# Moving one positions tile and one turned-maxima tile to idle PSUM banks in a windowed-attention block

## The chip, the cores and the metric

The kernel runs on one core of one Trainium2 chip. The metric is the device time of one execution in microseconds (us). Engines are named as in the profile: PE is TensorE, DVE is VectorE, ACT is ScalarE, POOL is GpSimd, SP is SyncE, which here only issues DMAs.

## The reference

An attention block over 8 images of 32 x 32 tokens with 384 channels: LayerNorm, attention in 14 x 14 windows (the image padded to 42 x 42) with 12 heads of 32 channels and decomposed relative positions, projection, residual, LayerNorm, a GELU MLP of width 1536, residual.

```python
h = layernorm(x, n1_w, n1_b)
win, pad_hw = window_partition(h, WS)                  # 9 windows of 14 x 14 an image
qkv = win.reshape(bw, N, DIM) @ qkv_w + qkv_b
attn = jnp.einsum('bqc,bkc->bqk', q * scale, k)
rel_h = jnp.einsum('bhwc,hkc->bhwk', r_q, Rh)          # query times relative rows
rel_w = jnp.einsum('bhwc,wkc->bhwk', r_q, Rw)
attn = softmax(attn + rel_h[..., None] + rel_w[..., None, :])
x = shortcut + window_unpartition(attn @ v) @ proj_w + proj_b
return x + gelu(layernorm(x, n2_w, n2_b) @ lin1_w + lin1_b) @ lin2_w + lin2_b
```

## The kernel before

The program has a setup, a first stage (LayerNorm and attention, up to about 1280 us) and a second stage (projection and MLP). The change lies in the first stage alone. Each engine has a program of its own, written out by hand, and semaphores tie them together; nothing is reordered.

The first stage goes through 8 images and, in each, through 3 groups of 4 heads: the opening (g = 0), middle (g = 1) and third group (g = 2). A group is two pairs of heads, n = 2g (the even pair) and n = 2g + 1 (the odd pair). `first` (line 378) works on the even pair and at the same time projects the next group; `second` (line 419) works on the odd pair, and in the middle group it also turns and normalises the next image. The last group of the last image projects nothing, so 23 groups of 24 have a next group.

In `first` PE runs, in this order: the projections q0 and q1 of the next group (9 matmuls each, the scores of the even pair's first window between those of q1), positions T0, scores, positions T4, v0 and v1 with the other scores between them, T1, the turned maxima M of the even pair, T2, T3, the first scores of the odd pair, k0 and k1 with more of these, and then the columns (scores once more, transposed, for the softmax) and the values. A positions tile Tk (line 251) is the product of the next group's queries with the table of relative positions for two tiles of tokens: six matmuls into one bank of PSUM. T0 to T3 cover the four whole windows, T4 the rest.

PSUM has eight banks in four pairs: `pa` for projections, positions, turned tiles and maxima; `ps` for scores; `pt` for columns; `po` for values. `pa` is used in a fixed order that a list gives (lines 44 to 68): each use takes the other bank, and `fill` waits until the use two places before it has been evacuated. ACT evacuates positions (`t_out`, line 499), v (`v_out`) and maxima (`max_out`, line 510), in the same order as PE fills; q and k are copied by ACT (`q_k`, line 483) and then their low part is made by DVE (`q_k_lo`, line 675), which frees the bank. The banks of `pt` are in use from the first columns of a pair to its last exps.

A chain of DMAs hangs on the positions. SP stores T0 and T1 together, then T2 and T3 (`keep`, line 905; `windows_out`, line 182, two DMAs a half), reads them back shifted (`windows_in`, line 191); PE turns them (`turn_rel`, line 282), DVE splits them into RT (`rel_out`, lines 695 and 697) and SP places them in Xs (`place_rel`, line 903), where the scores of the next pairs read them (line 302). SP's queue issues in this order in a group: `place_q` and `place_rel` of the odd pair, `keep`, the sums of the softmax, `windows_in`, the rows of the odd pair's maxima, the store of the heads, `place_q` and `place_rel` of the next even pair. POOL's queue: keys of the odd pair, values, in the opening group the load of the next image, `rest_out` of T4, the rows of the even pair's maxima (line 171), the read of the rest, the spread of the softmax sums (line 800, which waits for `windows_in`), in the middle group `rstd` of the next image, then keys of the next even pair. DVE divides (line 725) once the spread has landed, and in the middle group it normalises the next image (line 640) after `rstd` and ahead of RT.

Of the kernel before, what the change touches and what calls it, by code (L numbers as in the profile page):

```python
# [19 lines left out]
G = NH // 4  # L20
# [10 lines left out]
NC = CUT - NR  # L31
# [11 lines left out]

BEFORE_MAX = ["q0", "q1", "T0", "T4", "v0", "v1", "T1"]
AFTER_MAX = ["T2", "T3", "k0", "k1"]
QK = ("q0", "q1", "k0", "k1")
# [5 lines left out]
def pa_uses(last):  # L52


    uses = []
    for g in range(G):
        a, b = 2 * g, 2 * g + 1
        more = g < G - 1 or not last
        uses += [(a, u) for u in BEFORE_MAX] if more else []
        uses += [(a, "M")]  # L60
        uses += [(a, u) for u in AFTER_MAX] if more else []
        uses += [(b, "M")]
        uses += [(b, u) for u in R_USES + V_USES] if more else []
        uses += [(b, u) for u in LN_USES] if g == 1 and not last else []
    return {u: k for k, u in enumerate(uses)}


START_USES = ["q0", "q1", "T0", "T4", "T1", "T2", "T3", "k0", "k1", "v0", "v1"]
PROLOGUE_USES = LN_USES + START_USES + V_USES + R_USES
# [58 lines left out]
def stage1(nc, ctx, dram, t):  # L128
# [5 lines left out]
    s_pa = [sem("pa0_full"), sem("pa1_full")]  # L134
    s_pf = [sem("pa0_evacuated"), sem("pa1_evacuated")]
    s_hi, s_ht = sem("h_hi"), sem("h_split")
    s_tw, s_twp, s_rr, s_rrp = (sem(k) for k in ("t_windows_stored", "t_rest_stored", "rel_windows_read", "rel_rest_read"))
# [72 lines left out]
    def _(pe):  # L210
# [40 lines left out]
        def positions(D, k, n, uses):  # L251


            use = uses(n, f"T{k}")
            bank = fill(use)
            for j in range(2 * k, 2 * k + 2):
                at = TROW * (j % 2)
                for a, b in ((0, 0), (0, 1), (1, 0)):
                    mm = pe.matmul(bank[0:ROWS[j], at:at + TROW], Q[:, D % 2, a, AT[j]:AT[j] + ROWS[j]], RB[:, b, :],
                                   start=(a, b) == (0, 0), stop=a == 1)  # L260
            mm.then_inc(s_pa[use[0]], 1)

# [49 lines left out]
        def turn_max(i, n, uses):  # L312

            use = uses(n, "M")
            bank = fill(use)
            pe.wait_ge(s_red, 12 * (6 * i + n + 1))
            pe.transpose(bank[0:20, 0:128], Mx[:, n % 2, :], ident[:, :]).then_inc(s_pa[use[0]], 1)

        def columns(i, n, u):
# [3 lines left out]
            if u == 0:  # L323
                pe.wait_ge(s_md[z], 64 * (3 * i + n // 2 + 1))
            wait(pe, s_exp, 12 * (6 * i + n) + u - 1)
            bank = pt[:, u % 2]
# [51 lines left out]
        def first(i, g, last, uses):  # L378
# [5 lines left out]
            if more:  # L384
# [3 lines left out]
                positions(D, 0, n, uses)  # L388
                scores(i, n, range(1, 2))
                positions(D, 4, n, uses)  # L390
                qkv(ni, ng, n, "v0", uses, lambda k: scores(i, n, range(2 + k, 3 + k)))
                qkv(ni, ng, n, "v1", uses, lambda k: scores(i, n, range(5, 6)) if k == 0 else None)
                positions(D, 1, n, uses)
                turn_max(i, n, uses)
                for k in (2, 3):
                    positions(D, k, n, uses)
                scores(i, n + 1, range(1))
# [53 lines left out]
        for name in START_USES:  # L451
            if name[0] == "T":
                positions(0, int(name[1]), 4, start)
            else:
                qkv(0, 0, 4, name, start)
        for k in range(3):
            turn_v(k, 5, start)
# [9 lines left out]
    def _(act):  # L467
# [30 lines left out]

        def t_out(k, n, uses):

            use = uses(n, f"T{k}")
            bank = full(use)
            if k < 4:
                act.copy(TSW[0:HALF, :, 2 * k:2 * k + 2, :],
                         bank[0:HALF, 0:2 * TROW].rearrange("p (t h n) -> p h t n", t=2, h=2)).then_inc(s_pf[use[0]], 1)
            else:
                act.copy(TSR[0:NR, 0, :], bank[0:NR, 0:TROW])
                act.copy(TSR[0:NC, 1, :], bank[0:NC, TROW:2 * TROW]).then_inc(s_pf[use[0]], 1)

        def max_out(i, n, uses):  # L510

            use = uses(n, "M")
            bank = full(use)
            wait(act, s_md[1 - n % 2], 64 * (3 * i + (n + 1) // 2))
            act.activation(M2[:, :], bank[0:20, 0:128], ACT.Copy, scale=-1.0).then_inc(s_pf[use[0]], 1)

# [37 lines left out]
        def projected(i, g, n, name, uses):  # L554
            if name[0] == "T":
                t_out(int(name[1]), n, uses)
            elif name[0] == "v":
                v_out(i, g, n, name, uses)
            else:
                q_k(i, g, n, name, uses)  # L560
# [221 lines left out]
    def _(pool):  # L782
# [51 lines left out]
        def group(i, g, first, last, uses):  # L834
# [9 lines left out]
            if more:  # L844
                rest_out(ni, ng, uses(n, "T4"))
            use = uses(n, "M")
            waits(pool, (s_pf[use[0]], use[1] + 1))
            max_rows(pool, n)
# [32 lines left out]
    def _(sp):  # L881
# [23 lines left out]
        def keep(i, g, n, uses):  # L905

            for k in range(2):
                evacuated(uses(n, f"T{2 * k + 1}"))
                windows_out(sp, g, k)

# [575 lines left out]
```

## Time and profile before

| | |
|---|---|
| median of 3 runs | 2253.36 us (2248.19 to 2256.72) |
| the profiled execution | 2253.67 us, span 2251.6 us |
| PE busy | 2060.2 us, 91% |
| DVE, ACT, POOL busy | 50%, 33%, 28% |
| mean granted PE clock | 0.965 |

The span is from the first to the last instruction in the profile; what the device time has beyond it lies around the program. Busy time is the union of an engine's instructions. A wait is idle time of an engine, put down to what ended it. In a timeline a row is a run of like instructions, its start and its length in us, and in brackets the idle time ahead of it and what ended that. The granted clock is a share of full speed: 1.00 is 2.4 GHz, 0.5 is 1.2 GHz.

### The profile page before, as it was taken

The numbers are of one execution on the slowest core, as the hardware profiler recorded it, in microseconds if no ns is written. First come the engines' busy times: TensorE is split into PE (matmuls) and PEld (weight loads), VectorE is DVE, ScalarE is ACT, GpSimd is POOL, SyncE is SP. The second block draws the span as 40 slices with busy tenths as digits, with TensorE's granted clock in tenths as the row PEclk, the third lists the DMA queues.
The fourth block names the chain that finished last, engine by engine and source line by source line (L and its number), as shares of the span: only waits on it lengthen the run. The fifth ranks groups of instructions, "written<-read, shape, count | busy, mean of one in ns | idle before, by whom it ended". The sixth has DMA issues, their size and how long they took to land. (4 is left out here: it accounts for less than half of the span.)

```text
span 2251.6 us, 35344 instructions
## 1 busy us (share of the span) xinstructions
PE 2060.2 (91%) x13536; PEld 1738.9 (77%) x13536; DVE 1134.7 (50%) x2326; ACT 751.9 (33%) x1637; POOL 624.3 (28%) x965
## 2 busy tenths in 40 slices
PE   3799899899999999999998469999999999999999
PEld 2677777777777777777776359999999999999998
DVE  5355454454554545545534165555555555555553
ACT  4245444443554444444543231111111111111111
POOL 1432434334434343343233121111111111111110
PEclk9899999999999999999999679999999999999999
DMA  2655756757557666575567241111111111101000
GB/s 81 132 119 122 162 129 144 158 120 154 133 132 167 137 146 152 122 155 131 127 147 153 83 141 42 43 42 43 42 42 42 42 42 33 34 34 38 28 29 29
DMA packets 150987, 216.80 MB, mean 96 GB/s; under 512 B 79543, under 2 KB 110755, under 8 KB 150856
## 3 DMA queue, kind: packets, MB, share of 16 engines
q1 hardware_dynamic: 100728, 132.69, 22.5%
q0 software_dynamic: 50128, 82.34, 17.5%
q8 instruction: 84, 1.38, 0.3%
q14 instruction: 47, 0.39, 0.1%
HBM read 69.64 MB, written 46.79 MB: 52 GB/s over the span
## 5 line engine op out<-in xcount | busy, mean ns | idle before, releaser
L1169 PE MATMUL pY<-W,Hd 128*128 128x384 f32 x2304 | 408.7, 335 | 0.0
L1169 PEld LDWEIGHTS pY<-W,Hd 128*128 128x128 f32 x2304 | 399.9, 188 | 1.2
L1156 PE MATMUL pH<-h2T,W 128*128 128x512 f32 x1728 | 396.9, 391 | 3.7 <-DVE h2T L1261 3.7
L1156 PEld LDWEIGHTS pH<-h2T,W 128*128 128x128 f32 x1728 | 325.4, 189 | 71.4 <-issue 4.1
L237 PE MATMUL pa<-hT,Wqkv 128*128 128x512 f32 x1296 | 369.7, 411 | 2.1 <-DVE hT L654 1.6
L714 DVE TENSOR_REDUCE Mx<-ps 98x2 f32<-98x392 f32 (+2 forms) x576 | 276.6, 521 | 163.8 <-PE ps L302 135.7
L237 PEld LDWEIGHTS pa<-hT,Wqkv 128*128 128x128 f32 x1296 | 228.2, 195 | 40.1 <-issue 5.4
L1205 ACT ACTIVATE GH<-pH,lb 128x512 f32<-128x512 f32 x192 | 132.5, 690 | 374.3 <-PE pH L1156 367.9
L346 PE MATMUL pt<-Xs,Ks 128*98 128x196 f32 (+2 forms) x1920 | 242.6, 270 | 0.0
L532 ACT ACTIVATE P<-pt 98x392 f32<-98x392 f32 x384 | 170.4, 492 | 180.7 <-PE pt L346 179.2
L346 PEld LDWEIGHTS pt<-Xs,Ks 128*98 128x98 f32 (+2 forms) x1920 | 206.6, 174 | 30.4 <-ACT P L532 17.4
L372 PE MATMUL po<-P,V 98*33 98x196 f32 (+2 forms) x1920 | 199.4, 330 | 0.0
L1269 DVE CAST Hd<-GH 128x512 fp32r<-128x512 f32 x192 | 102.1, 532 | 137.6 <-ACT GH L1205 137.3
L302 PE MATMUL ps<-Ks,Xs 127*98 127x196 f32 x768 | 126.6, 275 | 47.0 <-DMA Xs<-RT 42.7
L1307 POOL TENSOR_TENSOR X<-X,pb 128x384 f32<-128x384 f32 x64 | 79.8, 1279 | 316.2 <-DMA X<-in_x 292.9
L302 PEld LDWEIGHTS ps<-Ks,Xs 127*98 127x98 f32 x768 | 100.2, 175 | 85.9 <-issue 47.9
L1198 ACT ACTIVATE GH<-pX,n2b,n2w 128x512 f32<-128x512 f32 x48 | 35.8, 776 | 367.8 <-PE pX L1147 356.7
L1271 DVE TENSOR_TENSOR Hd<-GH,Hd 128x512 fp32r<-128x512 f32 x192 | 153.9, 801 | 6.6
L1135 PE MATMUL pX<-Wp,A 128*128 128x384 f32 x576 | 108.0, 346 | 33.7 <-DMA lb<-in_lin_b 30.1
L1135 PEld LDWEIGHTS pX<-Wp,A 128*128 128x128 f32 x576 | 105.0, 196 | 34.3 <-DMA lb<-in_lin_b 30.4
L372 PEld LDWEIGHTS po<-P,V 98*33 98x33 f32 (+2 forms) x1920 | 93.2, 112 | 46.0 <-ACT P L532 1.7
L204 POOL DMA_DIRECT2D TS<-positions_rest x192 | 111.4, 604 | 57.3 <-DMA positions_rest<-TS 55.0
(123 smaller groups left out, 2365.2 us busy)
## 6 DMA issues: line engine op xcount, KB each, us to landing
Ks<-K POOLq DMA_DIRECT2D x96, 256.0 KB, 5.1
Xs<-Q SPq DMA_DIRECT2D x96, 256.0 KB, 6.1
Xs<-RT SPq DMA_DIRECT2D x96, 224.0 KB
positions_windows<-TS SPq DMA_DIRECT2D x96, 165.4 KB
Ks<-K POOLq DMA_DIRECT2D x96, 128.0 KB, 6.1
AOn<-AOraw POOLq DMA_DIRECT2D x96, 128.0 KB, 6.6
R<-sums POOLq DMA_DIRECT2D x24, 512.0 KB, 8.4
heads_out<-AOn SPq DMA_DIRECT2D x24, 512.0 KB, 4.4
```

What stands on the lines that cost most here:

```text
L204: pool.dma_start(dst, src).then_inc(s_rrp, 16)
L237: mm = pe.matmul(bank[:, :], Wqkv[:, a, k, col], hT[:, b, k, tok], start=(k == 0 and (a, b) == (0, 0)), stop=(k == KB - 1 and a == 1))
L302: mm = pe.matmul(ps[0:HALF, e, 196 * d:196 * d + 196], Qe[:, AT[2 * w + d]:AT[2 * w + d] + HALF], Ke[:, 196 * w:196 * w + 196], start=True ...
L346: mm = pe.matmul(bank[0:rows, at:at + nq], lhs, Xs[:, z, e, q0:q0 + nq], start=a == 0, stop=a == 1)
L372: mm = pe.matmul(bank[64 * e:64 * e + HD + 1, at:at + nq], vals(e), p[0:rows, p0:p0 + nq], start=k == 0 and kind != "own", stop=k == len(p ...
L532: act.activation(p[0:HALF, 0:392], bank[0:HALF, 0:392], ACT.Exp).then_inc(s_exp, 1)
L714: dve.tensor_reduce(dst, src, AX.X, ALU.max).then_inc(s_red, 1)
L1135: mm = pe.matmul(bank[:, 0:DIM], A[:, a, k, 128 * j:128 * j + 128], Wp[:, b, k, :], start=(k == 0 and (a, b) == (0, 0)), stop=(k == G - 1 ...
L1156: mm = pe.matmul(pH[:, m % 2], W1[:, a, k, 128 * m:128 * m + 128], hT[:, b, k], start=(k == 0 and (a, b) == (0, 0)), stop=(k == KB - 1 and ...
L1169: mm = pe.matmul(pY[:, j, 0:DIM], Hd[:, a, m, 128 * j:128 * j + 128], W2[:, b, m], start=(m == 0 and (a, b) == (0, 0)), stop=(m == FB - 1 ...
L1205: act.activation(GF[:, m % 2, :], pH[:, m % 2], ACT.Gelu, bias=t["lb1"][:, m:m + 1]).then_inc(s_gelu, 1)
L1271: dve.tensor_tensor(Hd[:, 1, m], GF[:, m % 2], Hd[:, 0, m].bitcast(F32), ALU.subtract).then_inc(s_gl, 1)
```

## The change

T1 leaves `pa` and goes to bank 0 of `pt`, M of the even pair to bank 1. Both banks are idle from the exps of the pair before to the columns of the even pair. Each gets semaphores of its own: T1 waits until the last T1 was evacuated and the exps that read bank 0 are done, M until all exps of the pair before are done; the first columns wait for T1's copy, the second for M's. In PE's order T1 moves in front of T4 and T2 to T1's old place in front of M; ACT copies T1 right behind T0. The list of `pa` loses T1 and the even pair's M. `windows_out` of the first half now waits for T1's own semaphore. In the prologue T1 goes behind T0 in the same way.

```diff
-BEFORE_MAX = ["q0", "q1", "T0", "T4", "v0", "v1", "T1"]
-AFTER_MAX = ["T2", "T3", "k0", "k1"]
+BEFORE_MAX = ["q0", "q1", "T0", "T4", "v0", "v1", "T2"]
+AFTER_MAX = ["T3", "k0", "k1"]
...
-        uses += [(a, "M")]
...
-START_USES = ["q0", "q1", "T0", "T4", "T1", "T2", "T3", "k0", "k1", "v0", "v1"]
+START_USES = ["q0", "q1", "T0", "T4", "T2", "T3", "k0", "k1", "v0", "v1"]
...
         def positions(D, k, n, uses):
-            use = uses(n, f"T{k}")
-            bank = fill(use)
+            if k == 1:
+                wait(pe, s_t1f, D)
+                bank, full = pt[:, 0], s_t1
+            else:
+                use = uses(n, f"T{k}")
+                bank, full = fill(use), s_pa[use[0]]
...
         def turn_max(i, n, uses):
-            use = uses(n, "M")
-            bank = fill(use)
+            if n % 2:
+                use = uses(n, "M")
+                bank, full = fill(use), s_pa[use[0]]
+            else:
+                wait(pe, s_exp, 12 * (6 * i + n))
+                bank, full = pt[:, 1], s_m
...
             if u == 0:
                 pe.wait_ge(s_md[z], 64 * (3 * i + n // 2 + 1))
+                pe.wait_ge(s_t1f, min(3 * i + n // 2 + 2, G * B))
+            if u == 1:
+                pe.wait_ge(s_mf, 3 * i + n // 2 + 1)
...
                 scores(i, n, range(1, 2))
+                wait(pe, s_exp, 12 * (6 * i + n) - 1)
+                positions(D, 1, n, uses)
                 positions(D, 4, n, uses)
...
-                positions(D, 1, n, uses)
+                positions(D, 2, n, uses)
                 turn_max(i, n, uses)
-                for k in (2, 3):
-                    positions(D, k, n, uses)
+                positions(D, 3, n, uses)
...
@@ ACT: t_out takes bank 0 of pt for T1, max_out bank 1 for the even pair @@
-                t_out(int(name[1]), n, uses)
+                t_out(3 * i + g, int(name[1]), n, uses)
+                if name == "T0":
+                    t_out(3 * i + g, 1, n, uses)
...
@@ POOL: rows of the even pair's maxima @@
-            use = uses(n, "M")
-            waits(pool, (s_pf[use[0]], use[1] + 1))
+            waits(pool, (s_mf, 3 * i + g + 1))
...
@@ SP @@
         def keep(i, g, n, uses):
-            for k in range(2):
-                evacuated(uses(n, f"T{2 * k + 1}"))
-                windows_out(sp, g, k)
+            sp.wait_ge(s_t1f, 3 * i + g + 1)
+            windows_out(sp, g, 0)
+            evacuated(uses(n, "T3"))
+            windows_out(sp, g, 1)
```

## Rows read from the trace of the kernel before

**Rows 1.** Waits of PE: line, releaser: us in total, times, longest us

```profile
PE ps L302 <- DMA Xs<-RT: 42.7, 14, 7.4
...
PE pa L282 <- DVE RT L697: 14.5, 7, 3.0
PE pa L259 <- DVE Q L685: 13.6, 22, 1.0
...
PE pa L269 <- DVE V L668: 5.4, 3, 3.5
PE pa L317 <- ACT VT L496: 4.0, 23, 0.2
...
PE pa L259 <- ACT TS L504: 3.6, 23, 0.2
```

**Rows 2.** Timeline of PE in a third group: start, length, instructions, [idle before]

```profile
343.34 0.75 PE L259 MATMUL pa<-RB,Q 128*98 128x216 f32 x6
343.93 0.53 PE L302 MATMUL ps<-Ks,Xs 127*98 127x196 f32 x4
345.07 0.89 PE L259 MATMUL pa<-RB,Q 128*112 128x216 f32 x6 [0.61 <-DVE Q L685]
...
351.89 0.77 PE L259 MATMUL pa<-RB,Q 128*98 128x216 f32 x6
352.83 0.28 PE L317 MATMUL pa<-ident,Mx 128*20 128x128 f32 x1 [0.17 <-ACT VT L496]
353.26 1.44 PE L259 MATMUL pa<-RB,Q 128*98 128x216 f32 x12 [0.16 <-ACT TS L504]
354.54 0.53 PE L302 MATMUL ps<-Ks,Xs 127*98 127x196 f32 x4
354.91 0.89 PE L237 MATMUL pa<-hT,Wqkv 128*128 128x512 f32 x3
```

**Rows 3.** Timeline of ACT in the same group, behind v1

```profile
352.09 0.69 ACT L496 ACTIVATE VT<-pa,qkvb 128x512 f32<-128x512 f32 x1 [2.26 <-PE pa L237]
```

**Rows 4.** Timeline of PE: scores that wait for Xs<-RT

```profile
133.71 0.58 PE L302 MATMUL ps<-Ks,Xs 127*98 127x196 f32 x4 [1.93 <-DMA Xs<-RT]
...
252.74 0.95 PE L302 MATMUL ps<-Ks,Xs 127*98 127x196 f32 x4 [5.21 <-DMA Xs<-RT]
...
1049.73 0.57 PE L302 MATMUL ps<-Ks,Xs 127*98 127x196 f32 x4 [1.14 <-DMA Xs<-RT]
...
1228.63 0.58 PE L302 MATMUL ps<-Ks,Xs 127*98 127x196 f32 x4 [1.78 <-DMA Xs<-RT]
```

**Rows 5.** Timeline of all engines in a middle group

```profile
298.50 3.55 SPq L182 DMA_DIRECT2D positions_windows<-TS  x4
...
306.70 0.83 SPq L191 DMA_DIRECT2D TS<-positions_windows  x2
...
312.02 0.69 POOL L800 DMA_DIRECT2D R<-sums  x1 [6.18 <-DMA TS<-positions_windows]
...
315.04 3.99 DVE L640 TENSOR_SCALAR X<-X,MV,RS 98x384 f32<-98x384 f32 x10 [5.68 <-POOL RS L787]
...
320.15 0.65 PE L282 MATMUL pa<-ident,TS 112*112 112x112 f32 x2 [2.90 <-DVE RT L697]
```

**Rows 6.** Waits of POOL

```profile
POOL R L800 <- DMA TS<-positions_windows: 95.2, 22, 6.7
```

**Rows 7.** Six stretches behind RT: length, busy (count) by engine, granted clock, DMA

```profile
165.88:186.25 20.37, 19.56 (x151) 14.92 (x151) 11.08 (x28) 11.61 (x27) 4.05 (x9) 0.76 0.56 130
...
620.45:636.51 16.06, 15.26 (x151) 11.68 (x151) 11.05 (x28) 11.29 (x27) 4.06 (x9) 1.00 0.71 163
...
sum 107.63, PE 102.80 PEld 78.13 DVE 66.01 ACT 68.69 POOL 22.63; mean PE 17.13 PEld 13.02 DVE 11.00 ACT 11.45 POOL 3.77
```

**Rows 8.** DMA issues (KB each), and one stretch with its DMA share and GB/s

```profile
positions_windows<-TS SPq DMA_DIRECT2D x96, 165.4 KB
...
384.00:398.00 14.00, 13.20 (x78) 10.83 (x78) 7.10 (x14) 4.86 (x12) 10.88 (x19) 1.00 0.98 181
```

More of the change, by code:

```diff
@@ L135, in stage1 @@
     s_pf = [sem("pa0_evacuated"), sem("pa1_evacuated")]
+    s_t1, s_t1f, s_m, s_mf = (sem(k) for k in ("t1_full", "t1_evacuated", "first_maxima_full", "first_maxima_evacuated"))
     s_hi, s_ht = sem("h_hi"), sem("h_split")
@@ L260, in positions @@
                                    start=(a, b) == (0, 0), stop=a == 1)
-            mm.then_inc(s_pa[use[0]], 1)
+            mm.then_inc(full, 1)
         def turn_v(k, n, uses):
@@ L312, in turn_max @@
         def turn_max(i, n, uses):
-            use = uses(n, "M")
-            bank = fill(use)
+            if n % 2:
[4 more added lines that the diff above has]
+                bank, full = pt[:, 1], s_m
             pe.wait_ge(s_red, 12 * (6 * i + n + 1))
-            pe.transpose(bank[0:20, 0:128], Mx[:, n % 2, :], ident[:, :]).then_inc(s_pa[use[0]], 1)
+            pe.transpose(bank[0:20, 0:128], Mx[:, n % 2, :], ident[:, :]).then_inc(full, 1)
         def columns(i, n, u):
@@ L455, in _ @@
                 qkv(0, 0, 4, name, start)
+            if name == "T0":
+                positions(0, 1, 4, start)
         for k in range(3):
@@ L497, in v_out, with t_out @@
                            bias=t["qkvb"][:, 6 + g:7 + g]).then_inc(s_pf[use[0]], 1)
-        def t_out(k, n, uses):
-            use = uses(n, f"T{k}")
-            bank = full(use)
+        def t_out(D, k, n, uses):
+            if k == 1:
+                act.wait_ge(s_t1, D + 1)
+                bank, free = pt[:, 0], s_t1f
+            else:
+                use = uses(n, f"T{k}")
+                bank, free = full(use), s_pf[use[0]]
             if k < 4:
                 act.copy(TSW[0:HALF, :, 2 * k:2 * k + 2, :],
-                         bank[0:HALF, 0:2 * TROW].rearrange("p (t h n) -> p h t n", t=2, h=2)).then_inc(s_pf[use[0]], 1)
+                         bank[0:HALF, 0:2 * TROW].rearrange("p (t h n) -> p h t n", t=2, h=2)).then_inc(free, 1)
             else:
                 act.copy(TSR[0:NR, 0, :], bank[0:NR, 0:TROW])
-                act.copy(TSR[0:NC, 1, :], bank[0:NC, TROW:2 * TROW]).then_inc(s_pf[use[0]], 1)
+                act.copy(TSR[0:NC, 1, :], bank[0:NC, TROW:2 * TROW]).then_inc(free, 1)
         def max_out(i, n, uses):
-            use = uses(n, "M")
-            bank = full(use)
+            if n % 2:
+                use = uses(n, "M")
+                bank, free = full(use), s_pf[use[0]]
+            else:
+                act.wait_ge(s_m, 3 * i + n // 2 + 1)
+                bank, free = pt[:, 1], s_mf
             wait(act, s_md[1 - n % 2], 64 * (3 * i + (n + 1) // 2))
-            act.activation(M2[:, :], bank[0:20, 0:128], ACT.Copy, scale=-1.0).then_inc(s_pf[use[0]], 1)
+            act.activation(M2[:, :], bank[0:20, 0:128], ACT.Copy, scale=-1.0).then_inc(free, 1)
         def pads(N):
@@ L555, in projected @@
             if name[0] == "T":
-                t_out(int(name[1]), n, uses)
+                t_out(3 * i + g, int(name[1]), n, uses)
+                if name == "T0":
+                    t_out(3 * i + g, 1, n, uses)
             elif name[0] == "v":
@@ L845, in group @@
                 rest_out(ni, ng, uses(n, "T4"))
-            use = uses(n, "M")
-            waits(pool, (s_pf[use[0]], use[1] + 1))
+            waits(pool, (s_mf, 3 * i + g + 1))
             max_rows(pool, n)
```

## The prediction

> **What bounds the kernel now.** I read the page first (busy shares, slices), then TensorE's waits, then TensorE's timeline over one group, last the timelines of the queues that release it. TensorE is busy 91% of the span, so only the time in which it stands still, or runs at its lower clock, can be won; its matmuls are the same after the change. Its waits [rows 1] fall into two kinds. Three are small and come in nearly every one of the 23 groups that project a next group: T4's matmuls wait for VectorE's low half of q1 (13.6 us, 22 times), the even pair's turned maxima for ScalarE's copy of v1 (4.0 us, 23 times), T2 for the copy of T1 (3.6 us, 23 times). These are waits for a free bank of `pa`: each use waits until the use two places before it is evacuated. The others are long and rarer: scores on the DMA Xs<-RT (42.7 us, 14 times), the third transpose of the relative positions on RT (14.5 us, 7 times), the last transpose of v (5.4 us, 3 times). The reader should see that the change touches the first kind directly, and the second only through the times at which DMAs start.
>
> **The change, part by part.**
>
> *T1 in front of T4.* In the timeline [rows 2] T0 starts at 343.34 and the scores behind it at 343.93: six positions matmuls take 0.59 us of TensorE's pace. Four scores take 0.37 us (354.54 to 354.91), so TensorE could go on at 344.30; T4 starts at 345.07, when q1's bank is free. That is 0.77 us lost. T1 needs no bank of `pa` now; it fills 0.59 us of the hole. T4 keeps its moment, because VectorE's release does not move, and so does all up to the end of v1.
>
> *T2, maxima, T3 behind v1.* Before: T1 at 351.89, the maxima at 352.83 after v1's copy, T2 and T3 from 353.26, the next scores at 354.54: 2.65 us. After: T2 at 351.89 in T1's place (it needs v0's bank, as T1 did), the maxima right behind it at about 352.5 in their own bank, T3 waiting for v1's copy as the maxima did, so at 352.83; one T of the pair in 353.26 to 354.54 takes 0.64, so the scores come at 353.47. That is **1.07 us earlier per group**. The copy of v1 [rows 3] starts at 352.09 and lies ahead of all moved copies on ScalarE, so it does not move. The copy of the maxima stays about where it was, now behind T2's copy instead of T1's; POOL's rows of maxima therefore start as before, while the columns that read them come up to 1.07 us sooner.
>
> *Waits added.* Each group has three more semaphore waits on TensorE's queue (T1 and the maxima trade one for one, T1 has one more for the exps, columns two). Behind them stand all later matmuls, but what they ask for (the exps of the pair before, T1's copy, the maxima's copy) is done long before. The nearest rows are the scores, which carry a wait in front of each bank and run on without idle time [rows 2]: zero. The other end is one matmul's place, 0.59/6 = 0.10 us each: 3 x 0.10 x 23 = 7 us. I take zero.
>
> *What swallows the gain.* The odd pair's scores, right behind T3, wait in 7 of the 23 groups for Xs<-RT (first and last of them 5.21 and 1.14 us [rows 4]), six of these in groups that start an image, where the next image is loaded. That DMA is issued at the start of the group, which the change does not move, so these groups gain nothing. The other two such groups gain 2 x 1.07 = 2.1 us. The seven third groups show no wait: 7 x 1.07 = 7.5. Of the eight middle groups one waits already; the landing in the other seven is not in any row, each gains 0 to 1.07, and I take half: 3.7. **Sum 13.3 us**, between 9.6 and 17.1 (the seven at nothing, or whole).
>
> *The store of T0 and T1.* `windows_out` for the first half now waits for T1's copy alone and leaves some 7 us earlier, when SP's queue is past `place_rel`. Before, its two DMAs are issued right ahead of the second half's two: four from 298.50, landed at 306.70, 8.2 us [rows 5]. The second half is issued half of 3.55 later, at 300.3, and lands 6.4 us after that. If the four share a rate, two take 4.1 us and land 2.3 sooner; if latency sets it, nothing is won. I take 1.4, a little above the middle. With T3's own 1.07 the windows are back 2.5 us earlier. On this hangs a chain [rows 5]: windows read back, POOL's spread of the sums at 312.02, rstd, normalise at 315.04, and RT, for which TensorE waits 2.90 us at 320.15. POOL's spread waits for the windows 22 times [rows 6]. The six middle groups with a LayerNorm hold 13.9 of the 14.5 us on RT [rows 1]; TensorE arrives there 0.54 us earlier on average, the release comes 2.5 earlier, so each wait loses up to 1.96: **11 us**.
>
> *The lower clock.* After those waits TensorE runs for a while at half clock. The same work, from the waiting transpose to the next q0, takes 20.37 us at a granted 0.76 in the first image and 16.06 us at 1.00 in the fourth; the six add up to 107.63 [rows 7], so 107.63 - 6 x 16.06 = 11.3 us go to the clock. With waits under 1 us I count on **10** of it (bounds 0 and 11.3).
>
> *Smaller terms.* Five even-pair scores wait 7.3 us in all (the first 1.93, the last 1.78 [rows 4]) on place_rel behind the divide, which waits for the same spread; as the odd pair's wait takes most of it back, 2.5. The v waits [rows 1], same chain: 2.8. The prologue, a serial chain up to the longest wait of 7.4 [rows 1]: T4's wait filled 0.6 and the store 1.4, so 2. Against: odd-pair waits grown by 1.07 that bring the lower clock once more, 1.5; the store amid the load of the next image, 3 (below).
>
> **The sum:** 13.3 + 11 + 10 + 2.5 + 2.8 + 2 - 1.5 - 3 = 37 us. The profiled execution took 2253.67 us (span 2251.6), 0.3 above the median, so 2253.67 - 37 = **2216 us**.
>
> **A row against a rule.** From 384 to 398 us, in an opening group, DMA engines are 0.98 busy at 181 GB/s [rows 8]. The early store, 2 x 165.4 KB, enters just there, behind Xs<-RT in SP's queue; it takes 339 KB / 181 GB/s = 1.9 us of the engines. If it queues behind, Xs<-RT lands as before; if it shares, Xs<-RT lands up to 1.9 us later. I take 3 us over seven groups, a quarter of that. The Trainium skill, "DMA: Bandwidth & Descriptors", section "Issuing engines are not separate DMA queues", says that DMAs of all issuing engines interleave on the same 16 engines, which speaks for the dearer end; its section "Two DMAs through the same engine are not ordered" has descriptors of one queue on one engine start in order, which speaks for the cheaper. By the first rule alone the sum would be 37 - 10 = 27.
>
> **Rivals.**
> 1. *The chain does not shorten* (the store's landing is bound by latency, not by what is queued ahead). The RT waits lose only what T3 gains less what TensorE gains, 6 x 0.5 = 3, the clock nothing: 13 + 3 = 16 less 3, so 2240. Against it: 8.2 us for four DMAs against 3.55 of issue.
> 2. *Everything before a DMA wait is swallowed*: middle and third groups meet Xs<-RT or the maxima rows as the opening ones do. Only the RT waits move, and these little: 2250. Against: no third group waits now.
> 3. *The transfers move up with their chain.* The even pair's Xs<-RT leaves 1.4 us sooner, frees SP's queue for the odd pair's, and the 23.8 us of odd-pair waits shrink by about 1.4 in each of 13 groups: 18 more, 2198.
> 4. *Slower:* the early store shares the engines with Xs<-RT in all 15 opening and middle groups, 1.9 us each, 28 us, and brings the lower clock in the seven middle groups, 1.5 each, 10. With only the third groups' 7.5 gained and RT unmoved: 2253.67 + 38 - 7.5 = 2284. It decides from 1.3 us of delay per group (15 x 1.3 = 11.3 + 7.5). Against it: the order within SP's queue.
>
> **How the numbers follow.** Forecast 0.52, rival 1 0.17, rival 2 0.09, rival 3 0.17, rival 4 0.05. The forecast's own ends: waits dear (7), DMA at 1.9 (10) and half the clock term (5) against everything whole, 2238 to 2205. The range reaches into rivals 3 and 1: **2194 to 2243**. Half a per cent, 11 us, is about what this kernel's measurement can tell: faster needs under 2242. Rival 1 lies at that edge and gives two thirds to faster: 0.52 + 0.17 + 0.11 = 0.80; same 0.06 + 0.09 = 0.15; slower 0.05.
>
> **What would show it.** TensorE's waits on VT and TS gone or under 0.1 us each, the wait of T4 at most 0.2; T3 starting where the maxima started; TensorE's pace from the end of v1 to the odd pair's scores 1.6 us in third groups; the opening groups' Xs<-RT waits about 1 us longer, their sum near 31 instead of 23.8. Two stores on SP some 7 us ahead of the other two, and the windows read back 5.0 us after the second half's issue, not 6.4. RT waits under 4 us in all, with a granted clock of 1.00 behind them. The forecast is wrong if RT waits stay while the store leaves early, or if third groups begin to wait for Xs<-RT.

## The result and the profile after

| | before | changed |
|---|---|---|
| median (4 runs each) | 2253.14 us (2248.19 to 2256.72) | 2220.59 us (2215.51 to 2224.12) |
| the profiled execution | 2253.67 us, span 2251.6 us | 2224.12 us, span 2222.2 us |
| PE busy | 2060.2 us, 91% | 2051.2 us, 92% |
| mean granted PE clock | 0.965 | 0.966 |

The ratio is 0.9855, with a 95% interval of 0.9824 to 0.9886: faster, by 32.6 us between the medians, 4.4 us short of the 37 that the forecast summed up. Where the time went differs more from the forecast than the sum does.

TensorE's waits in the changed kernel (line, releaser: us in total, times, longest):

```profile
PE ps L307 <- DMA Xs<-RT: 57.0, 19, 8.7
...
PE pa L287 <- DVE RT L722: 5.1, 5, 1.6
...
PE pt L358 <- DMA Xs<-M: 1.3, 2, 0.9
...
PE pa L264 <- DVE Q L710: 0.4, 1, 0.4
```

Against [rows 1], one of T4's waits for q1 is left (0.4 us in all, before 13.6), the maxima's wait for v1 and T2's wait for T1 are gone (4.0 and 3.6 us), the waits for RT have fallen from 14.5 to 5.1, those of the v transposes for VectorE (5.4) are gone. New are two waits of the columns for the rows of the maxima (Xs<-M). The waits of the scores for Xs<-RT have risen from 42.7 to 57.0 us.

TensorE's timeline in the third group of the second image, the counterpart of [rows 2]:

```profile
332.21 0.75 PE L264 MATMUL pa<-RB,Q 128*98 128x216 f32 x6
...
333.17 0.77 PE L264 MATMUL pt<-RB,Q 128*98 128x216 f32 x6
333.94 0.89 PE L264 MATMUL pa<-RB,Q 128*112 128x216 f32 x6
...
340.80 0.76 PE L264 MATMUL pa<-RB,Q 128*98 128x216 f32 x6
341.40 0.27 PE L326 MATMUL pt<-ident,Mx 128*20 128x128 f32 x1
341.74 0.84 PE L264 MATMUL pa<-RB,Q 128*98 128x216 f32 x6
342.41 0.53 PE L307 MATMUL ps<-Ks,Xs 127*98 127x196 f32 x4
```

T1 (to `pt`) fills the hole ahead of T4. From T2 to the odd pair's scores it takes 342.41 - 340.80 = 1.61 us (before 2.65, forecast 1.58). From the even pair's first scores to the odd pair's the group takes 342.41 - 331.13 = 11.28 us; before, 354.54 - 342.26 = 12.28.

What became of these groups as wholes is worked out from the starts of TensorE's scores, last RT transposes and next projections in both timelines, summed over the groups of a kind, in us:

| | even to odd scores | to the last RT transpose | to the next projection | to the next scores | sum |
|---|---|---|---|---|---|
| 8 opening, before | 124.0 | 146.1 | 95.4 | 34.8 | 400.3 |
| changed | 122.8 | 152.6 | 95.1 | 33.1 | 403.6 |
| 8 middle, before | 100.7 | 153.5 | 137.4 | 25.1 | 416.8 |
| changed | 101.7 | 147.8 | 127.8 | 25.1 | 402.3 |
| 7 third, before | 86.1 | 121.7 | 92.8 | 26.4 | 327.0 |
| changed | 79.0 | 121.7 | 83.3 | 25.9 | 309.9 |

The opening groups lose 3.3 us, the middle groups gain 14.5, the third groups 17.1, the prologue 0.6 (first scores at 83.89 instead of 84.53): 28.9 of the 29.55 us between the two profiled executions. The second stage gains nothing.

The six stretches behind RT, which [rows 7] show before, and six of the opening groups, from the odd pair's scores to the last RT transpose, in the changed kernel (stretch: length, busy (count) of PE, PEld, DVE, ACT, POOL, granted clock, DMA share, GB/s):

```profile
163.41:180.87 17.46, 16.65 (x150) 12.83 (x151) 10.97 (x28) 11.37 (x27) 4.09 (x9) 0.91 0.68 152
311.50:327.55 16.05, 15.25 (x153) 11.67 (x151) 10.96 (x28) 11.91 (x29) 5.41 (x11) 1.00 0.76 169
...
sum 97.73, PE 92.90 PEld 71.20 DVE 65.25 ACT 69.22 POOL 28.75; mean PE 15.48 PEld 11.87 DVE 10.88 ACT 11.54 POOL 4.79
...
246.28:266.03 19.75, 19.75 (x144) 15.49 (x144) 9.43 (x18) 7.59 (x20) 5.55 (x10) 0.86 0.35 100
...
sum 117.79, PE 116.48 PEld 91.22 DVE 56.47 ACT 45.53 POOL 32.54; mean PE 19.41 PEld 15.20 DVE 9.41 ACT 7.59 POOL 5.42
```

The same six opening stretches, and the third groups from the last RT transpose to the next projection, in the kernel before:

```profile
252.74:272.02 19.28, 19.28 (x144) 15.29 (x144) 9.34 (x18) 7.61 (x20) 5.58 (x10) 0.88 0.32 86
...
sum 111.29, PE 111.06 PEld 87.18 DVE 56.07 ACT 45.63 POOL 32.68; mean PE 18.51 PEld 14.53 DVE 9.34 ACT 7.60 POOL 5.45
...
371.92:383.82 11.90, 11.90 (x122) 9.07 (x120) 4.04 (x11) 7.48 (x20) 4.54 (x9) 1.00 0.85 207
522.48:537.76 15.28, 13.49 (x122) 10.04 (x120) 3.89 (x11) 7.59 (x20) 4.56 (x9) 0.89 0.80 183
...
sum 92.80, PE 87.42 PEld 66.20 DVE 28.00 ACT 52.72 POOL 31.02; mean PE 12.49 PEld 9.46 DVE 4.00 ACT 7.53 POOL 4.43
```

Behind RT 107.63 - 97.73 = 9.9 us are won: five of the six run at a granted clock of 1.00. The six opening groups lose 117.79 - 111.29 = 6.5 at lower granted clocks (0.86 to 0.93, before 0.88 to 1.00). They stand behind more waiting for Xs<-RT (29.7 us over the eight, 22.7 before), but the loss does not follow the single wait: 389.97 comes behind 3.22 us of it and takes 19.63, 686.03 behind 5.74 and takes 19.16. In the third groups two of seven stretches (15.28 and 17.77 us against 11.9) waited for v and then ran at half clock for a while; in the changed kernel all seven take 11.9.

### The profile page after: what moved, and what is told of

It reads as the page before. It is cut to its first block and busy times, and to the rows that moved or that the text cites. A ratio compares the mean times of both kernels' runs of the same rounds, so it can differ in the third digit from the quotient of the medians.

```text
span 2222.2 us, 35413 instructions
## 1 busy us (share of the span) xinstructions
PE 2051.2 (92%) x13536; PEld 1734.9 (78%) x13536; DVE 1134.5 (51%) x2326; ACT 748.3 (34%) x1637; POOL 620.4 (28%) x965
## 3 DMA queue, kind: packets, MB, share of 16 engines
q1 hardware_dynamic: 100728, 132.69, 22.7%
## 5 line engine op out<-in xcount | busy, mean ns | idle before, releaser
L238 PE MATMUL pa<-hT,Wqkv 128*128 128x512 f32 x1296 | 377.4, 417 | 2.1 <-DVE hT L679 1.6
L238 PEld LDWEIGHTS pa<-hT,Wqkv 128*128 128x128 f32 x1296 | 233.1, 199 | 40.6 <-issue 5.4
L358 PE MATMUL pt<-Xs,Ks 128*98 128x196 f32 (+2 forms) x1920 | 236.6, 266 | 1.3 <-DMA Xs<-M 1.3
L358 PEld LDWEIGHTS pt<-Xs,Ks 128*98 128x98 f32 (+2 forms) x1920 | 200.9, 169 | 31.2 <-ACT P L555 15.9
L384 PE MATMUL po<-P,V 98*33 98x196 f32 (+2 forms) x1920 | 193.9, 323 | 0.0
```

The costliest lines, as they stand in the source:

```text
L238: mm = pe.matmul(bank[:, :], Wqkv[:, a, k, col], hT[:, b, k, tok], start=(k == 0 and (a, b) == (0, 0)), stop=(k == KB - 1 and a == 1))
L358: mm = pe.matmul(bank[0:rows, at:at + nq], lhs, Xs[:, z, e, q0:q0 + nq], start=a == 0, stop=a == 1)
L384: mm = pe.matmul(bank[64 * e:64 * e + HD + 1, at:at + nq], vals(e), p[0:rows, p0:p0 + nq], start=k == 0 and kind != "own", stop=k == len(p ...
```

## The experiments

Three accounts stand against each other. Account A is the prediction's: what TensorE saves in a group is won wherever no DMA ends a wait behind it, and the early store of T0 and T1 adds its part through the windows' return; its rival B has the early store cost time amid other transfers. Account C has the store decide, and TensorE's own saving given back. Account D, formed after the first four runs, has the spread of the softmax sums and the next keys meet among the DMAs. Account E, formed after the first eight, has one figure for all of it: the distance between the windows' return and TensorE's arrival at the last RT transpose.

**The store alone held back.** Banks and order of the changed kernel; SP holds the first half's store back until T3 is out. That is later than in the kernel before, where the first half leaves as soon as T1 is copied.

```diff
             sp.wait_ge(s_t1f, 3 * i + g + 1)
-            windows_out(sp, g, 0)
             evacuated(uses(n, "T3"))
+            windows_out(sp, g, 0)
             windows_out(sp, g, 1)
```

> The changed kernel with one line moved: SyncE stores the first half of the positions (T0, T1) only after T3 has been copied, right ahead of the second half, as the kernel before does. All else as changed. Theory A (the early store shortens the chain behind the second half and costs the scores' DMA nothing): the windows come back 0.7 us later after the second half's issue than in the changed kernel (about 6.1 us in middle groups, not 5.4), TensorE's waits on RT rise from 5.1 to 8 to 10 us, the odd pair's waits for Xs<-RT stay at 38.5 us give or take 4, and the kernel takes 3 to 8 us more than the changed one. Theory B (the early store shares the DMA engines with Xs<-RT and is what lengthened the odd pair's waits in the changed kernel from 23.8 to 38.5 us): those waits fall to 31 us or less, and the kernel takes the same or up to 6 us less than the changed one.

2301.73 us, ratio 1.0216 (1.0183 to 1.0250): slower than the kernel before by 49 us, though TensorE keeps its gain (even to odd scores 344.55 to 355.85 in the second image's third group, 11.30). Both A and B missed it by far. B's waits came as it said (the odd pairs' for Xs<-RT fall from 38.8 to 23.0 us), its time did not. TensorE's waits:

```profile
PE pa L274 <- DVE V L693: 42.8, 12, 5.5
PE ps L307 <- DMA Xs<-RT: 40.5, 14, 8.7
...
PE pa L287 <- DVE RT L722: 23.6, 7, 4.2
```

The v transposes wait 42.8 us (5.4 before). How late the store is shows in the second image's third group. Before (ScalarE's copy of T1, SP's store, the copies of T2 and T3, SP's read):

```profile
352.69 0.52 ACT L504 COPY TS<-pa 98x432 f32<-98x432 f32 x1
353.24 3.55 SPq L182 DMA_DIRECT2D positions_windows<-TS  x4
354.15 1.12 ACT L504 COPY TS<-pa 98x432 f32<-98x432 f32 x2 [0.73 <-PE pa L259]
...
361.64 0.83 SPq L191 DMA_DIRECT2D TS<-positions_windows  x2
```

In this run (the copy of T3 and the store; the read is the first row of the next list):

```profile
356.05 0.52 ACT L523 COPY TS<-pa 98x432 f32<-98x432 f32 x1 [0.34 <-PE pa L264]
...
356.64 3.12 SPq L183 DMA_DIRECT2D positions_windows<-TS  x4
```

Before, the store starts 2.0 us ahead of the end of T3's copy (353.24 against 355.27) and the read follows that end by 6.4. Here the store starts 0.07 behind it (356.64 against 356.57), and the read follows by 9.0. The medians of the seven third groups, from the end of T3's copy to the read, are 8.4 us here, 6.2 before and 5.5 in the changed kernel. From the odd pair's first scores to the last RT transpose TensorE takes 17.4 us (median) in all three. So less time is left between read and transpose because the store is late, and not because TensorE is faster; the changed order with a store as early as before was not run.

The same group shows what follows. The timeline behind the second image's third group, in this run (the last row but one is VectorE's division by the sums, the last the v transpose that waits for it):

```profile
365.60 0.83 SPq L192 DMA_DIRECT2D TS<-positions_windows  x2
...
369.67 0.68 POOL L825 DMA_DIRECT2D R<-sums  x1 [7.02 <-DMA TS<-positions_windows]
...
373.26 0.56 POOL L850 DMA_DIRECT2D Ks<-K  x1 [2.91 <-PE pt L358]
...
373.54 0.42 PE L287 MATMUL pa<-ident,TS 112*112 112x112 f32 x2
...
383.01 1.23 DVE L750 TENSOR_TENSOR AOn<-AOn,R 128x1024 f32<-128x1024 f32 x1 [8.16 <-DMA R<-sums]
384.95 0.67 PE L274 MATMUL pa<-ident,VT 128*112 128x128 f32 x2 [5.50 <-DVE V L693]
```

and in the changed kernel:

```profile
348.55 1.13 SPq L192 DMA_DIRECT2D TS<-positions_windows  x2
...
352.94 0.68 POOL L825 DMA_DIRECT2D R<-sums  x1 [3.73 <-DMA TS<-positions_windows]
...
359.52 0.56 POOL L850 DMA_DIRECT2D Ks<-K  x1 [5.89 <-PE pt L358]
...
359.79 0.42 PE L287 MATMUL pa<-ident,TS 112*112 112x112 f32 x2
...
361.84 1.23 DVE L750 TENSOR_TENSOR AOn<-AOn,R 128x1024 f32<-128x1024 f32 x1 [0.74 <-DMA R<-sums]
```

POOL issues the spread of the sums when the windows have been read back, and the next pair's keys when TensorE's columns are done. The keys follow 6.6 us behind the spread in the changed kernel, and the sums are there 8.9 us after their issue (352.94 to 361.84). With the late store they follow 3.6 us behind, and the sums take 13.3 us (369.67 to 383.01). The median time to landing, over all 24 spreads, is 11.2 us here, 8.4 before, 8.3 in the changed kernel. Within this run, the 18 spreads that keys follow within 4.5 us land after 8.2 to 13.5 us (median 11.5), the four whose keys come 8.2 us or more behind after 7.7 to 9.1. Behind the sums come the division, the evacuation of v on the same engine, and TensorE. The third groups' stretch up to the next projection, in this run:

```profile
373.54:392.81 19.27, 13.77 (x123) 10.32 (x121) 3.98 (x11) 7.59 (x20) 4.57 (x9) 0.82 0.68 147
...
sum 127.24, PE 100.32 PEld 74.88 DVE 27.86 ACT 53.66 POOL 31.93; mean PE 14.33 PEld 10.70 DVE 3.98 ACT 7.67 POOL 4.56
```

127.2 instead of 83.3 us: 43.9 of the 78.2 us between this profiled execution (2302.31) and the changed one's, for the same work at a granted 0.81 to 0.89 and with waits. With the store this late the changed kernel loses all that it had won, and more. What its early store is worth against the store of before can't be read from this run.

**T1 alone.** T1 in its new bank and place, the maxima back in `pa` with their old semaphores.

```diff
+        uses += [(a, "M")]
         uses += [(a, u) for u in AFTER_MAX] if more else []
...
-            if n % 2:
-                use = uses(n, "M")
-                bank, full = fill(use), s_pa[use[0]]
-            else:
-                wait(pe, s_exp, 12 * (6 * i + n))
-                bank, full = pt[:, 1], s_m
+            use = uses(n, "M")
+            bank, full = fill(use), s_pa[use[0]]
```

> T1 alone is moved: T1 in bank 0 of pt in front of T4, stored early, T2 in T1's old place; the even pair's maxima stay in pa between T2 and T3. Theory A: T1 fills 0.59 us of the hole ahead of T4, and behind v1 the maxima wait for v1's copy (0.17) and T3 for T2's copy (0.16) as before, so in third groups the even pair's first scores stand 11.7 us ahead of the odd pair's (12.30 before, 11.28 with the whole change); the kernel comes to about 60% of the whole gain, 2232 to 2238 us. Theory C (the gain is mainly the early store's, by its chain): the kernel keeps nearly the whole gain, 2220 to 2226 us.

2220.55 us, ratio 0.9864 (0.9836 to 0.9893): the whole gain of the change. Even to odd scores take 11.72 us in a third group, as expected, so 0.44 more than with the maxima's bank, in each group. TensorE's waits tell why nothing is lost by that:

```profile
PE ps L308 <- DMA Xs<-RT: 47.1, 15, 9.2
...
PE pa L288 <- DVE RT L713: 7.4, 7, 1.3
...
PE pa L323 <- ACT VT L506: 4.1, 23, 0.2
...
PE pa L265 <- ACT TS L518: 3.5, 23, 0.2
```

The bank waits of 4.1 and 3.5 us are there, and the wait for RT is 2.3 longer than in the changed kernel; Xs<-RT is 9.9 shorter (47.1 against 57.0). In these two executions the maxima's bank trades one for the other.

**The maxima alone.** T1 to T3 in `pa`, behind v1, stored as before; the maxima in their new bank. The diff is against the changed kernel, and T1's parts in the other engines and the prologue go back in the same way.

```diff
-BEFORE_MAX = ["q0", "q1", "T0", "T4", "v0", "v1", "T2"]
-AFTER_MAX = ["T3", "k0", "k1"]
+BEFORE_MAX = ["q0", "q1", "T0", "T4", "v0", "v1", "T1"]
+AFTER_MAX = ["T2", "T3", "k0", "k1"]
...
-                positions(D, 2, n, uses)
+                positions(D, 1, n, uses)
                 turn_max(i, n, uses)
-                positions(D, 3, n, uses)
+                for k in (2, 3):
+                    positions(D, k, n, uses)
```

> The even pair's maxima alone are moved: they go to bank 1 of pt; T1 stays in pa behind v1 and is stored late, the order T1, maxima, T2, T3 stays. Theory A: T4 waits 0.61 us as before, T2 waits for v1's copy where the maxima did, T3 no longer waits; third groups come to 11.85 us from the even pair's scores to the odd pair's (12.30 before); the kernel takes 2238 to 2247 us. Theory C (the early store is what counts): 2250 to 2254 us.

2253.98 us, ratio 1.0020 (0.9995 to 1.0045): no change that can be measured, though even to odd scores take 347.00 - 335.12 = 11.88 instead of 12.28 us. TensorE's waits:

```profile
PE ps L302 <- DMA Xs<-RT: 48.5, 16, 11.3
...
PE pa L282 <- DVE RT L707: 15.9, 8, 3.1
PE pa L259 <- DVE Q L695: 14.2, 23, 1.0
PE pa L269 <- DVE V L678: 9.0, 5, 4.2
```

Against [rows 1] the waits for ScalarE (7.6 us) are gone, and those for Xs<-RT, RT and v are 5.8, 1.4 and 3.6 longer. In the third groups 2.9 us are won up to the odd scores and 5.0 lost behind the last RT transpose (97.8 against 92.8). Over all 23 groups 13.3 us are won up to the odd scores and 10.6 lost behind them; the prologue, the same program in both, took 2.9 longer in this execution. So 0.4 us of TensorE's time in each of 23 groups, some 9 us, shows nowhere in the median, as C has it. The distance between the windows' return and the last RT transpose is shorter here than before (table below): the saving lies between the copies of T1 and T3, that is, behind the start of the store.

**The image's load moved.** Changed kernel; the next image but one is loaded in the third group instead of the next one in the opening group.

```diff
-            if g == 0 and not last:
+            if g == 0 and first:
                 load_x(i + 1)
+            if g == G - 1 and i + 2 < B:
+                use = uses(3, "L8")
+                waits(pool, (s_pf[use[0]], use[1] + 1))
+                load_x(i + 2)
```

> The changed kernel, with GpSimd's load of the next image moved from the opening group to the third group of the image before (images 2 to 7; the first such load stays). Theory A (the odd pair's waits in opening groups, 32.6 us in seven groups with lower clock behind them, are set by the load that shares the DMA engines with Xs<-RT, and not by the early store): the waits of the images that no longer load in the opening group fall under 1.5 us each; third groups, which had 2 us of slack, may wait up to 3 us each; the kernel takes 2185 to 2212 us. Theory B (the early store lengthens them): the waits stay above 3 us each in opening groups and the kernel stays within 5 us of the changed one.

2211.90 us, ratio 0.9827 (0.9798 to 0.9857). The odd pairs' waits for Xs<-RT fall from 29.7 to 3.4 us in the opening groups and rise from 0 to 19.3 in the third ones, where the load now is. The waits follow the load: it is the load that makes the opening groups wait. B, by which they stay above 3 us each, falls here; the time just meets A's 2185 to 2212.

**The keys held back.** POOL waits until the sums have landed before it places the next even pair's keys, so that the two can't meet; in the late-store kernel, the changed one, the one before and the moved-load one.

```diff
                 k1 = uses(n, "k1")
+                if g or not first:
+                    waits(pool, (s_r, 16 * (3 * pi + pg + 1)))
                 place_k(ni, 2 * ng, ((s_pf[k1[0]], k1[1] + 1),))
```

> The kernel with the late store (2301.7 us), and one wait more on GpSimd's queue: the keys of the next even pair (Ks<-K) are sent only after the spread sums (R<-sums) have landed. Theory D (in the late-store kernel TensorE, 1.07 us a group earlier, releases Ks<-K 3.6 to 4.5 us after the spread is issued instead of 6, the two share the DMA engines, the sums land after 10 to 13.5 us instead of 8, and through divide the turned v waits): every spread lands within 9 us, the wait of the turned v falls from 42.8 us to under 5, the kernel takes 2230 to 2255 us. Theory A as first put (1.07 us a group is won on TensorE wherever no DMA wait follows, and the late store only costs the 0.7 us of its chain): the sums' landing is not what costs, and the kernel stays above 2285 us.

> The changed kernel with the same wait: keys of the next even pair after the spread sums have landed. Theory D: in the changed kernel Ks<-K already follows the spread by 6.2 us or more, so the wait finds little to mend: 2214 to 2222 us, the same within the measurement; the spreads that took over 9 us come to 8 or so. If the keys now arrive too late for the even pair's scores, waits on Ks<-K or on Xs<-RT appear there and the kernel is slower by 5 us or more.

> The kernel before with the same wait. Theory D: three of its spreads land after 10.5 us or more and cost the waits of the turned v (5.4 us) with lower clock behind them (third groups: 92.8 us from the last transpose to q0, where seven undisturbed ones are 83.4): both go, 2238 to 2250 us. If the early store alone matters, and not the meeting of the two transfers, the kernel stays at 2250 to 2254 us.

> The changed kernel with the load of the next image in the third group (2211.9 us) and the same wait on the keys. Theory D: the one wait of the turned v (2.0 us) and the lower clock behind it go; 2203 to 2212 us. If the keys come too late for the even pair's scores, 2212 us or more.

| | without | with the wait | ratio to before |
|---|---|---|---|
| late store | 2301.73 | 2317.71 | 1.0266 (1.0235 to 1.0297) |
| changed | 2220.59 | 2246.88 | 0.9976 (0.9949 to 1.0003) |
| before | 2253.14 | 2290.62 | 1.0170 (1.0131 to 1.0208) |
| load moved | 2211.90 | 2238.98 | 0.9926 (0.9903 to 0.9949) |

All are slower. For the late-store kernel and the one before that is against account D; for the other two it is the branch that was put down for keys that come too late. TensorE's waits in the late-store kernel with the keys held back:

```profile
PE ps L307 <- DMA Xs<-RT: 81.2, 22, 9.3
...
PE pa L287 <- DVE RT L722: 27.5, 8, 4.2
...
PE pa L274 <- DVE V L693: 5.2, 8, 1.7
```

The link that was in question is confirmed: with the keys out of the way the sums land in 8.3 us (median, 11.2 without) and the v waits fall from 42.8 to 5.2 us, the third groups' stretch from 127.2 to 89.3. But the keys leave later, nearer to the even pair's Xs<-RT (ahead of the second image's middle group 6.3 us before it instead of 10.8). From issue to landing that takes 12.5 us ahead of middle groups and 9.4 ahead of opening ones (medians; 8.6 and 8.3 without the wait), and the wait for Xs<-RT doubles (40.5 to 81.2). That it is the keys that delay Xs<-RT is read from these times and not shown by a run of its own. So A's figure for this kernel (above 2285 us) came true without its reason: the sums' landing does cost. Holding the keys back did not take the cost away in any of the four kernels.

**All positions ahead of v1.** If the distance counts, the second half should be stored earlier too. T2 and T3 go in front of v1: in the changed kernel, in the one before (with its banks, T1 to T3 ahead of v1), and in the one with the load moved. For the kernel before:

```diff
-BEFORE_MAX = ["q0", "q1", "T0", "T4", "v0", "v1", "T1"]
-AFTER_MAX = ["T2", "T3", "k0", "k1"]
+BEFORE_MAX = ["q0", "q1", "T0", "T4", "v0", "T1", "T2", "T3", "v1"]
+AFTER_MAX = ["k0", "k1"]
...
-                qkv(ni, ng, n, "v1", uses, lambda k: scores(i, n, range(5, 6)) if k == 0 else None)
                 positions(D, 1, n, uses)
-                turn_max(i, n, uses)
+                scores(i, n, range(5, 6))
                 for k in (2, 3):
                     positions(D, k, n, uses)
+                qkv(ni, ng, n, "v1", uses)
+                turn_max(i, n, uses)
```

> The changed kernel with T2, the last scores and T3 put ahead of v1, so that both halves of the positions are stored some 2 to 3 us sooner while TensorE's work stays the same (two waits for a bank, some 0.3 us a group together, are new). Theory E (what decides the time of the first stage is the time that lies between the windows' return and TensorE's last transpose of them; in third groups it was 8.3 us in the late-store kernel at 2302 us, 9.9 with the maxima alone at 2254, 10.5 before at 2253, 11.2 with T1 alone and in the changed kernel, both at 2221): it grows to 13 us or so, the waits on RT (5.1 us) go, and the kernel takes 2200 to 2215 us. Theory A (TensorE's own 1.07 us): the kernel is 0 to 8 us slower than the changed one, 2220 to 2229, by the new bank waits.

> The kernel before, all positions and maxima in pa, with T1, the last scores, T2 and T3 put ahead of v1: no bank of pt is used, T4 still waits for q1's bank, and TensorE's waits for banks stay about as large as before (some 1 us a group), but the store leaves 2 to 3 us sooner. Theory E: the time between the windows' return and the last transpose grows from 10.5 to 12.5 us or more, and the kernel takes 2212 to 2228 us, about what the change brings, without its banks. Theory A: TensorE's waits are what counts; 2250 to 2262 us.

> The changed kernel with the load of the next image in the third group (2211.9 us) and the positions ahead of v1. Theory E: waits on RT (10.6 us) and of the turned v (2.0 us) fall to 3 us or less together, the odd pair's waits in third groups stay, 2193 to 2207 us. If the transfers only move into each other, 2210 us or more.

2204.00 us, ratio 0.9813 (0.9784 to 0.9843), for the changed kernel; 2223.23, 0.9884 (0.9859 to 0.9909), for the one before; 2197.69, 0.9780 (0.9747 to 0.9814), with the load moved, which is below both kernels of this case (below the changed one by 0.8% by the ratios, 1.0% by the medians). The one before keeps its bank waits:

```profile
PE ps L302 <- DMA Xs<-RT: 45.3, 15, 12.6
...
PE pa L259 <- DVE Q L686: 14.5, 24, 1.0
```

and still gets nearly all that the change brought, by reordering alone: its RT and v waits have left the head of the list. In its third groups TensorE takes no less from the even pair's scores to the last RT transpose (208.5 us over the seven, 207.8 before), and behind it 83.4 instead of 92.8: what is won there comes from the earlier chain alone. Account A, by which that kernel should have stayed near 2250 to 2262, falls.

The distance in seven kernels that share the load's place: from the issue of the windows' read on SP to the start of the last RT transpose on TensorE, the median of the seven third groups (in the rows above 359.79 - 348.55 = 11.24 and 373.54 - 365.60 = 7.94); VectorE's waits for R<-sums in all; the seven third groups' sum from the last RT transpose to the next projection; the median time.

| | distance | VectorE for sums | third groups behind RT | us |
|---|---|---|---|---|
| changed, late store | 8.25 | 94.7 | 127.2 | 2301.73 |
| maxima alone | 9.86 | 46.6 | 97.8 | 2253.98 |
| before | 10.49 | 33.4 | 92.8 | 2253.14 |
| changed | 11.17 | 18.6 | 83.3 | 2220.59 |
| T1 alone | 11.25 | 14.4 | 83.4 | 2220.55 |
| changed, T2 and T3 ahead of v1 | 13.96 | 10.9 | 83.4 | 2204.00 |
| before, T1 to T3 ahead of v1 | 14.39 | 18.5 | 83.4 | 2223.23 |

From 8 to 11 us the time falls as the distance grows, though the second and third row can't be told apart in time. Beyond, the distance brings no more in the third groups, and TensorE's own time counts after all: the last two rows, with like distances, differ by 19.2 us. Their profiled executions (2202.12 and 2225.57 us) differ by 23.5, of which 9.9 lie in the seven third groups, 6.1 in the middle ones, 3.6 in the opening ones and 4.2 ahead of the first scores. Of the 4.2 only a part belongs to the change: in the four kernels with the prologue of before, the first scores start at 84.5 to 87.6 us, in the seven with the changed one and its early store at 83.4 to 86.8, with means 1.8 apart. The rest is what the banks are worth where the chain of DMAs doesn't take it back.

## Why the prediction was right in sum and wrong in steps

- **TensorE's steps in a group** held: T1 fills the hole, T4's wait is gone, T2 to the scores 1.61 us (1.58), a third group 1.02 us shorter (1.07). One wait of T4 took 0.4 us where the forecast allowed 0.2. The added waits cost nothing that shows; new among TensorE's waits are only the two for the rows of the maxima, 1.3 us together, which the columns now reach sooner.
- **"What swallows the gain" failed.** Of the 13.3 us, 7.4 are there (7.1 in the third groups and 1.2 in the opening ones, while the middle ones take 0.9 longer). The middle groups, taken at half, now wait 9.1 us for Xs<-RT where before one waited 1.1 [rows 4]. More than a size is wrong: the step took TensorE's time as won where no wait stood in the profile of before. The maxima alone show 0.4 us a group won on TensorE and nothing in time; the reordering alone shows nothing won on TensorE in the third groups up to the last RT transpose and 30 us in time. A wait that isn't there yet is no proof of slack.
- **The store of T0 and T1** had the right mechanism and the wrong size. In third groups the windows' read leaves SP 5.5 us after the second half's store (median; 6.1 before), so 0.7 sooner and not 1.4, and in middle groups, where the RT waits are, 5.9 us (6.1). The RT waits fall by 9.4 (11) to 5.1, where the forecast's sign was under 4, and part of that is luck: 5.7 us are the waits of 2.90 and 2.83 in two groups in which TensorE now first waits 1.07 and 2.02 for Xs<-RT and so comes later. In the other four they fall by 4.1, where the step has 7.1. But the chain's other branch, the sums, the division and v, was a "smaller term" of 2.8 us; the third groups alone won 9.5 there, waits and clock. In the changed kernel a store held back until T3 is out costs 81 us. POOL's wait for the windows [rows 6] fell from 95.2 us to 56.9, which the forecast read as a step on the way to RT alone.
- **The lower clock** came out at 9.9 us behind RT (10). Against it stood 1.5 for opening groups; it was 6.5.
- **Smaller terms:** the prologue gave 0.6 in this pair of executions (2), 1.8 in the means over eleven kernels given above; the even pairs' waits for Xs<-RT fell from 7.3 to 5.8 us (2.5 taken).
- **The early store amid the load** was put at 3 us between 0 and 13. The SP queue in the second image's opening group and the scores it serves, in the changed kernel:

```profile
225.80 6.95 SPq L927 DMA_DIRECT2D Xs<-RT  x2
232.79 9.99 SPq L183 DMA_DIRECT2D positions_windows<-TS  x4
...
246.28 0.95 PE L307 MATMUL ps<-Ks,Xs 127*98 127x196 f32 x4 [5.58 <-DMA Xs<-RT]
```

  The scores run 246.28 - 225.80 = 20.48 us after the issue of Xs<-RT begins; before, 252.74 [rows 4] - 232.20 (the same row on SP, before) = 20.54. In this group the store right behind it in the queue doesn't delay it. That is the cheaper end, and it agrees with the in-order start that the Trainium skill, "DMA: Bandwidth & Descriptors", section "Two DMAs through the same engine are not ordered", states for one queue of one engine. The same section says that the descriptors are pipelined; the sums, issued by POOL ahead of the keys and yet later when the keys follow closely, agree with that half of it.

  Over the six opening groups with such a wait before, Xs<-RT lands 19.3 us after its issue before and 19.4 in the changed kernel (means). With the late store it is 17.8, but with T2 and T3 ahead of v1, where the store is early too, 18.0, and single groups lie between 15.0 and 20.9. So a cost against the store of before doesn't show, and a smaller one isn't excluded.
- **The rivals.** Rival 2's picture, that middle groups meet Xs<-RT too, came true in part; the third groups didn't. Rival 3's didn't: the odd pairs' waits grew from 23.8 to 38.8 us. Rival 1's doubt was right in part: the landing behind the second half shortened by 0.3 us in middle groups and 0.7 in third ones, not by 1.4. Rival 4's delay by the store didn't show.
- **The sum** came near by errors that offset each other: 5.9 us too much in the first term, 5.0 too little for the clock of the opening groups, against 6.7 more behind the last RT transpose in third groups and 3 for the store that didn't show.

What stays open: the distance was never varied by itself, only through the store, the order and the banks, which move other transfers too; what TensorE's saving alone does with the store left as before was tried for the maxima only; and which transfers of the image's load hold Xs<-RT back was not tried beyond moving the load as a whole.

## What to carry to other kernels

Where a faster engine and a chain of DMAs meet again and again, measure the distance between them before counting an engine's saving. A saving ahead of the chain's start moves both; one between the chain's start and the meeting shrinks the distance (the maxima alone, 10.49 to 9.86 us) and can come back as late data and a lower clock, and the profile of before shows no wait at that place. First move the start of the chain forward (here the store of the half that is ready, then the positions ahead of v1), then save time on the engine. A transfer's median time to landing, compared between two kernels, tells a frequent collision in one row (11.2 against 8.3 us); a rare one, as in the kernel before, shows in the single landings alone (up to 12.2 us).

## What the runs showed of the hardware that was not expected

- The spread of the sums, 512 KB, lands 8.3 to 8.4 us after its issue (median of 24, changed and before), and 11.5 us (median of 18, late store) when the next keys are issued 3.6 to 4.5 us behind it by the same engine: here a transfer's time wasn't settled when it had been issued.
- A wait costs TensorE more than itself: of the twelve opening stretches of 144 matmuls that the two lists of stretches hold, one, behind a wait of 2.0 us, took 17.43 us at a granted 1.00; the eleven behind waits of 2.4 to 6.7 us took 18.55 to 19.86 at 0.86 to 0.93.
- Holding a transfer back until another has landed cost 16 to 37 us in each of four kernels, though it did end the collision that it was made for.
